# A fused spectral and attention kernel: who multiplies the key cubes, and in which order four engines are called

## The chip, the cores and the metric

The program runs on one core of a Trainium2 chip. Its engines are TensorE (PE), VectorE (DVE), ScalarE (ACT), GpSimd (POOL) and SyncE (SP), which issues DMAs. The time is the device time in microseconds, the median of a few runs. A profile is one further execution; its times are on the trace's own clock from the span's start.

## The reference

Each of 32 images (128 channels of 56 x 56, float32) passes four layers. Cut to what matters here, the fourth is:

```python
x = x + conv3x3_depthwise(x); x = x + ffn(x)          # "f": front half
# attention over 8 x 8 windows of 7 x 7 tokens
q = relu(xw @ wq.T) + eps; k = relu(xw @ wk.T + pos) + eps; v = xw @ wv.T
q, k = focus(q), focus(k)     # t**3 / norm(t**3) * norm(t)
z = 1 / (q . sum(k) + eps);  y = q (k^T v) z;  y = y + depthwise5x5(v);  x = x + proj(y)
x = x + conv3x3_depthwise(x); x = x + ffn(x)          # "b": back half
```

The layers before it take an image's sums and maximum, drop a box around the maximum, and twice go to a spectrum, find its peaks, scale it and come back ("spectral layers"). `focus` is where the cubes come from: k**3, with the norms of k and of k**3.

## The kernel before

Everything is written by hand, engine by engine, with semaphores. One `step_(i)` of each compute engine works on four images at once: the attention and the back half of image i (`att`), the front half of i + 1 (`mid`), the spectral layers of i + 2 (`front`), the maximum and sums of i + 3 (`pre`). The text of `step_` is the order of the engine's queue; no scheduler stands behind it, and every engine works through its queue in order, waiting at semaphores.

An image is cut into 8 bands of 8 windows (r = 0 to 7), four pairs of windows to a band. For each band:

- PE `project_keys(r)` (L1774) into PSUM; DVE `add_position` (L1175) and `relu_keys` (L1179) make `k1`; ACT `key_squares` (L574) makes `k2` = k1 squared and the sums; then the product `k3 = k2 * k1`, 128 x 512, in two buffers: in the kernel before, GpSimd's `cubes_and_residual` (L437). ACT `key_sixths` (L586) squares `k3`; DVE `key_reciprocals`, `key_variance`; ACT `scale_keys` (L596); PE `keys_values` (L1818); ACT `take_kv`; PE `attend` (L1830); DVE `denominators` (L1209), `normalizers`, `take_y` (L1220). `add_position(r + 1)` waits for `k3(r)`.
- Queries go the same way; their cubes (`query_cubes`, L1186) are made by DVE already.
- GpSimd also copies the band of the residual into `x5p` (L438), behind each cube, and issues the four stores of a finished image (L443).

The rest of DVE's queue lies between these: `expand_add` (L1137) adds the spectral result of image i + 1, `tap_f` (L1152) and `tap_b` (L1249) are the taps of the two depthwise convolutions (4 chunks of 8 taps each on 128 x 784 elements; each tap needs the one before it of its chunk), `box`/`drop` (L1038, L1046), `attn_add` (L1236), `ffn_add_f`, `ffn_add_b` (L1260), and the search for peaks in the spectrum (`peaks`, L1068 to L1115, first stage `es`), followed by `scale_spectra` (L1124). The second `scale_spectra` of image i + 2 releases PE `inverse`, `inverse_rows` (L1722, L1730), a round trip of the maps through DRAM by SP (L394, L399), and with it PE `expand` (L1741) and DVE `expand_add` of the next step.

Of the kernel before, what the change touches and what calls it, by code (L numbers as in the profile page):

```python
# [148 lines left out]
def build(nc, ios, offs, n_img):  # L149
# [6 lines left out]
    with ctx:  # L156
# [260 lines left out]
        def _(pool):  # L417
# [28 lines left out]
            def step_(i):  # L446
                for r in range(NB):
                    cubes_and_residual(i, r)
# [11 lines left out]
        def _(act):  # L460
# [180 lines left out]
            def step_(i, att, mid, front, pre):  # L641
                j = i + 2
                if mid:
                    conv_init_f(i + 1, 0)
                if att:
                    key_sixths(i, 0)
                    take_queries(i, 1)
                    query_sixths(i, 0)
# [3 lines left out]
                    spread_values(i, 0)  # L652
                    take_queries(i, 2)
                    take_values(i, 0)
                    key_sixths(i, 1)
                if mid:
                    conv_init_f(i + 1, 1)
                if att:
                    spread_values(i, 1)
                    take_values(i, 1)  # L660
                    query_sixths(i, 1)
                    take_kv(i, 0)
                if mid:
                    conv_init_f(i + 1, 2)
                if att:
                    query_eps(i, 0)
                    key_squares(i, 2)
                    scale_keys(i, 1)
                    query_squares(i, 2)
                    spread_values(i, 2)  # L670
                    take_values(i, 2)
                    key_sixths(i, 2)
                if mid:
                    relu_f(i + 1, 0)
                    conv_init_f(i + 1, 3)
                if att:
                    query_eps(i, 1)
                    query_sixths(i, 2)
                    take_queries(i, 3)
                    take_kv(i, 1)  # L680
                    key_squares(i, 3)
                    spread_values(i, 3)
                    scale_keys(i, 2)
                    query_squares(i, 3)
                    key_sixths(i, 3)
                    query_eps(i, 2)
                    query_sixths(i, 3)
                    take_queries(i, 4)
                    take_kv(i, 2)
                if mid:  # L690
                    relu_f(i + 1, 1)
                if att:
                    query_squares(i, 4)
                    key_squares(i, 4)
                    query_sixths(i, 4)
                    take_values(i, 3)
                    scale_keys(i, 3)
                    key_sixths(i, 4)
                    take_queries(i, 5)
                    spread_values(i, 4)  # L700
                    query_eps(i, 3)
                if mid:
                    relu_f(i + 1, 2)
                if att:
                    take_kv(i, 3)
                if front:
                    hidden(j)
                if att:
                    query_squares(i, 5)
                    key_squares(i, 5)  # L710
                    take_values(i, 4)
                    scale_keys(i, 4)
                    key_sixths(i, 5)
                    query_sixths(i, 5)
                    spread_values(i, 5)
                    take_queries(i, 6)
                if mid:
                    relu_f(i + 1, 3)
                if att:
                    take_kv(i, 4)  # L720
                    take_values(i, 5)
                    query_squares(i, 6)
                    key_squares(i, 6)
                    query_eps(i, 4)
                    scale_keys(i, 5)
                    query_sixths(i, 6)
                    key_sixths(i, 6)
                    take_kv(i, 5)
                    query_eps(i, 5)
                    take_queries(i, 7)  # L730
                    spread_values(i, 6)
                    take_values(i, 6)
                if mid:
                    relu_f(i + 1, 4)
                if att:
                    query_squares(i, 7)
                    scale_keys(i, 6)
                    key_squares(i, 7)
                if mid:
                    relu_f(i + 1, 5)  # L740
                if att:
                    take_kv(i, 6)
                    query_sixths(i, 7)
                    key_sixths(i, 7)
                    spread_values(i, 7)
                    query_eps(i, 6)
                    take_values(i, 7)
# [8 lines left out]
                if att:  # L756
# [5 lines left out]
                    take_yT(i, 4)  # L762
                if front:
                    take_projection(j, 0)
                    take_projection(j, 1)
                if att:
                    conv_init_b(i, 1)
                if front:
                    take_projection(j, 2)
                if att:  # L770
                    take_yT(i, 5)
# [5 lines left out]
                if pre:  # L777
                    sums(i + 3, 0)
                if front:
                    magnitudes(j, 0)  # L780
# [3 lines left out]
                if att:  # L784
                    take_yT(i, 6)
                    take_yT(i, 7)
                    relu_b(i, 0)
                if pre:
                    sums(i + 3, 1)
                if att:  # L790
                    conv_init_b(i, 2)
# [1357 lines left out]
```

## Time and profile before

| | |
|---|---|
| median of 3 runs | 5093.27 us (5092.66 to 5100.4) |
| profiled execution | 5108.89 us, span 5106.8 us |
| busy: PE, DVE, ACT, POOL | 89%, 89%, 63%, 13% of the span |
| GpSimd's cubes (L437) | 256, 368.5 us busy, mean 1440 ns |
| GpSimd's copies (L438) | 256, 235.4 us busy, mean 919 ns |

Busy time is the union of an engine's instructions. An instruction's duration in the trace overlaps the start of the next, so that what one costs its engine is the distance from its start to the next one's.

### The profile page before, as it was taken

To read this page: it belongs to the slowest core of one execution; us is meant where nothing else is said; L and a number is where in the kernel's file an instruction comes from.
4 is the path that set the end of the run, shared out by engine and by line. 5 is a ranking of instruction groups with operands and counts; after the bars stand their busy time and mean duration, and the time that the engine had idled before them with its cause. 6 is when DMAs were issued, how large, how long until landed. Compare 5 with 4: busy or idle time off the path is not lost.

```text
span 5106.8 us, 129587 instructions
## 1 busy us (share of the span) xinstructions
PE 4542.1 (89%) x50448; PEld 3225.3 (63%) x50448; DVE 4533.4 (89%) x9092; ACT 3197.6 (63%) x9735; POOL 677.7 (13%) x656
## 2 busy tenths in 40 slices
PE   4699999999999999999999989999989999988987
PEld 4466666666666666666666666666666666666655
DVE  4699999999999999999999999899999999999875
ACT  1266666566665566666577666566666667675555
POOL 1011111111111011111011111011111111111111
PEclk8799999999999999999999999999999999999998
DMA  1000011100011100010100010100011100101000
GB/s 58 20 21 27 20 33 33 33 21 27 20 33 33 33 16 32 21 33 33 33 17 31 20 33 33 33 16 32 21 33 33 33 24 24 33 21 33 20 14 14
DMA packets 83850, 140.19 MB, mean 27 GB/s; under 512 B 65953, under 2 KB 66579, under 8 KB 78995
## 3 DMA queue, kind: packets, MB, share of 16 engines
q1 hardware_dynamic: 73004, 80.52, 5.3%
q0 software_dynamic: 10240, 51.39, 2.5%
q8 instruction: 405, 6.64, 0.5%
q14 instruction: 201, 1.65, 0.1%
HBM read 67.64 MB, written 64.23 MB: 26 GB/s over the span
## 4 chain that ended last, share of the span: by engine, by line
PE 48%; DVE 32%; issue 7%; ACT 7%; DMA 3%; POOL 1%; SPq 1%; DVEq 0%; ACTq 0%; POOLq 0%
DVE yz L1249 8%; DVE work L1152 8%; PE FB L1762 5%; PE FB L1671 4%; PE FB L1754 4%; PE BM L1803 4%; PE QY L1861 3%; PE KV L1774 3%; PE KV L1844 2%; PE QY L1844 2%; PE FB L1714 2%; PE BM L1784 2%; PE FB L1741 2%; PE KV L1854 2%; DVE i L983 2%
## 5 line engine op out<-in xcount | busy, mean ns | idle before, releaser
L1152 DVE SCALAR_TENSOR_TENSOR work<-x2p,wts,work 128x784 f32<-128x784 f32 x1024 | 1081.2, 1061 | 9.5 <-ACT work L539 0.7
L1249 DVE SCALAR_TENSOR_TENSOR yz<-x5p,wts,yz 128x784 f32<-128x784 f32 x1024 | 1052.9, 1031 | 36.5 <-ACT yz L629 23.0
L437 POOL TENSOR_TENSOR k<-k 128x512 f32<-128x512 f32 x256 | 368.5, 1440 | 1752.7 <-ACT k L574 1431.0
L1884 PE MATMUL QY<-hid_b,wts 128*128 128x392 f32 x1024 | 389.3, 508 | 47.2 <-DVE x5p L1236 33.8
L443 POOL DMA_DIRECT2D out_dram<-yz x128 | 70.5, 551 | 2672.0 <-DVE yz L1260 2664.3
L1762 PE MATMUL FB<-hid_f,wts 128*128 128x392 f32 x1024 | 414.3, 529 | 6.5 <-DVE x4w L1166 3.0
L1754 PE MATMUL FB<-work,wts 128*128 128x392 f32 x1024 | 398.6, 512 | 12.5 <-DVE x2p L1137 9.8
L574 ACT ACTIVATE k<-k 128x128 f32<-128x128 f32 x1024 | 302.3, 301 | 141.8 <-DVE k L1179 135.0
L547 ACT ACTIVATE hid_f<-FB,b,wts 128x392 f32<-128x392 f32 x512 | 321.4, 677 | 83.3 <-PE FB L1754 75.0
L596 ACT ACTIVATE k<-k,kst 128x128 f32<-128x128 f32 x1024 | 327.3, 390 | 8.3
L1791 PE MATMUL KV<-wts,x4w 128*128 128x128 f32 x2048 | 296.8, 289 | 39.9 <-ACT vk L566 39.9
L1803 PEld LDWEIGHTS BM<-onecol,q 128*64 128x64 f32 x8192 | 266.9, 139 | 103.3 <-issue 53.3
L1774 PEld LDWEIGHTS KV<-wts,x4w 128*128 128x128 f32 x2048 | 265.0, 198 | 99.6 <-issue 83.1
L1884 PEld LDWEIGHTS QY<-hid_b,wts 128*128 128x128 f32 x1024 | 176.8, 190 | 225.8 <-ACT hid_b L638 81.5
L1791 PEld LDWEIGHTS KV<-wts,x4w 128*128 128x128 f32 x2048 | 259.9, 195 | 87.4 <-ACT vk L566 60.5
L1803 PE MATMUL BM<-onecol,q 128*64 128x1 f32 x8192 | 286.0, 199 | 31.9 <-ACT q L554 29.9
L638 ACT ACTIVATE hid_b<-KV,b,wts 128x392 f32<-128x392 f32 x256 | 171.0, 677 | 224.8 <-PE KV L1874 224.8
L1774 PE MATMUL KV<-wts,x4w 128*128 128x128 f32 x2048 | 299.9, 291 | 2.4 <-DVE k L1175 2.4
L586 ACT ACTIVATE k<-k 128x128 f32<-128x128 f32 x1024 | 300.1, 297 | 0.6 <-POOL k L437 0.6
L623 ACT ACTIVATE yT<-KV,wts 128x392 f32<-128x392 f32 x256 | 139.5, 584 | 253.4 <-PE KV L1854 250.0
L1818 PEld LDWEIGHTS QY<-vk,k 64*64 64x64 f32 x8192 | 147.1, 132 | 225.7 <-issue 221.8
L1818 PE MATMUL QY<-vk,k 64*64 64x66 f32 x8192 | 180.2, 224 | 106.6 <-DVE yz L1220 61.6
(239 smaller groups left out, 10221.1 us busy)
## 6 DMA issues: line engine op xcount, KB each, us to landing
img<-in_x_dram SPq DMA_DIRECT2D x32, 1568.0 KB, 6.8
out_dram<-yz POOLq DMA_DIRECT2D x128, 392.0 KB, 2.6
maps_dram<-xe_sb SPq DMA_DIRECT2D x128, 98.0 KB
scr<-maps_dram SPq DMA_DIRECT2D x256, 49.0 KB, 2.0
tabs<-in_tabs_dram SPq DMA_DIRECT2D x1, 1891.0 KB
wts<-in_wts_dram SPq DMA_DIRECT2D x1, 817.5 KB
img<-in_sel_dram SPq DMA_DIRECT2D x1, 306.2 KB
rows<-in_rows_dram SPq DMA_DIRECT2D x3, 64.0 KB
```

The costliest lines, as they stand in the source:

```text
L437: nc.gpsimd.tensor_tensor(k3[:, r % 2, :, :], k2[:, :, :], k1[:, :, :], ALU.mult).then_inc(k3_ready, 1)
L547: A(hid_f[:, j, :], F[j][:, 0:BPIX], ACT.Relu, scale=wat["f0_s1"][:, j:j + 1], bias=b1[:, j:j + 1]).then_inc(hf_ready, 1)
L596: last = A(k3[:, r % 2, p, :], k3[:, r % 2, p, :], ACT.Copy, scale=kst[:, 3, p:p + 1])
L1152: ins = V.scalar_tensor_tensor(d, x2v[:, c * CROW + dy:(c + 1) * CROW + dy, dx:dx + W], wat["dw0"][:, taps[k]:taps[k] + 1], d, ALU.mult, A ...
L1249: ins = V.scalar_tensor_tensor(d, x5v[:, c * CROW + dy:(c + 1) * CROW + dy, dx:dx + W], wat["dw1"][:, taps[k]:taps[k] + 1], d, ALU.mult, A ...
L1754: M(F[j][:, 0:BPIX], wat["f0w1"][:, j * C:(j + 1) * C], work[:, r * BPIX:(r + 1) * BPIX], start=True, stop=True).then_inc(hf_ps, 1)
L1762: ins = M(F[2][:, 0:BPIX], wat["f0w2"][:, j * C:(j + 1) * C], hid_f[:, j, :], start=(j == 0), stop=(j == 1))
L1774: ins = M(KV0[:, p * C:(p + 1) * C], x4w[:, w:w + 2, :].rearrange("p a b -> p (a b)"), wat["wkv"][:, 0:C], start=True, stop=True)
L1791: ins = M(KV1[:, p * C:(p + 1) * C], x4w[:, w:w + 2, :].rearrange("p a b -> p (a b)"), wat["wkv"][:, C:2 * C], start=True, stop=True)
L1803: ins = M(BM[e, at:at + 1], t[:, w, :], onecol[:, :], start=True, stop=True)
L1818: ins = M(kvq[d, w % 2, p, :], k3[e, r % 2, p, d], vk[e, r % 2, p, :, h, :], start=True, stop=True)
L1884: ins = M((BY, BQ)[r % 2][:, 0:BPIX], wat["f1w2"][:, j * C:(j + 1) * C], hid_b[:, r % 2, j, :], start=(j == 0), stop=(j == 1))
```

## The change

The product `k3 = k2 * k1` moves from GpSimd's queue to VectorE's (`key_cubes`, with the same waits), and GpSimd's loop is left with the copy of the residual, which waits for the front half and the previous image's last convolution alone. `box` waits for the image before also at its first two chunks. The orders in `step_` of ScalarE, VectorE and TensorE are written anew; the calls in them are the same, apart from the eight `key_cubes`. At the step's boundary `key_squares(0)` and `query_squares(0)` of ScalarE, and `project_keys(0)`, `project_queries(0)` and `expand(0)` to `expand(4)` of TensorE, stand at the head of a step instead of the end of the one before. SP's queue is the same.

```diff
-            def cubes_and_residual(i, r):
+            def residual(i, r):
                 if r == 0 and not first(i):
                     pool.wait_ge(x6_ready, i * NCH)
                 pool.wait_ge(x4_ready, i * NB + r + 1)
-                pool.wait_ge(k2_ready, i * NB + r + 1)
-                if r >= 2 or not first(i):
-                    pool.wait_ge(kvv_ps, i * NB + r - 1)
-                nc.gpsimd.tensor_tensor(k3[:, r % 2, :, :], k2[:, :, :], k1[:, :, :], ALU.mult).then_inc(k3_ready, 1)
...
-                if c >= 2:
+                if c >= 2 or not first(i):
                     dve.wait_ge(x0_ready, i * NCH + c - 1)
...
+            def key_cubes(i, r):
+                dve.wait_ge(k2_ready, i * NB + r + 1)
+                if r >= 2 or not first(i):
+                    dve.wait_ge(kvv_ps, i * NB + r - 1)
+                V.tensor_tensor(k3[:, r % 2, :, :], k2[:, :, :], k1[:, :, :], ALU.mult).then_inc(k3_ready, 1)
```

VectorE at the head of a step, before: `x2p<-FB,x2p` is expand_add, `k1<-KV,pos` and `k1<-k1,epsrow` are add_position and relu_keys, `q3` the query cubes, `kst` and `qst` the statistics, `work` a tap.

```order
L1175 TENSOR_TENSOR k1<-KV,pos 128x512
L1179 SCALAR_TENSOR_TENSOR k1<-k1,epsrow 128x512
L1137 TENSOR_TENSOR x2p<-FB,x2p 128x7x56 x5
L1186 SCALAR_TENSOR_TENSOR q3<-q1,cols,q2 128x8x49
L1175 TENSOR_TENSOR k1<-KV,pos 128x512
L1179 SCALAR_TENSOR_TENSOR k1<-k1,epsrow 128x512
L1191 RECIPROCAL kst<-kst 128x4
L1195 TENSOR_TENSOR kst<-kst 128x4
L1152 SCALAR_TENSOR_TENSOR work<-x2p,wts,work 128x784
```

The same place of VectorE in the changed kernel (its lines are numbered otherwise); `k3<-k2,k1` is a key cube.

```order
L1170 TENSOR_TENSOR k1<-KV,pos 128x512
L1174 SCALAR_TENSOR_TENSOR k1<-k1,epsrow 128x512
L1132 TENSOR_TENSOR x2p<-FB,x2p 128x7x56 x2
L1181 TENSOR_TENSOR k3<-k2,k1 128x512
L1132 TENSOR_TENSOR x2p<-FB,x2p 128x7x56 x3
L1187 SCALAR_TENSOR_TENSOR q3<-q1,cols,q2 128x8x49
L1132 TENSOR_TENSOR x2p<-FB,x2p 128x7x56
L1192 RECIPROCAL kst<-kst 128x4
L1170 TENSOR_TENSOR k1<-KV,pos 128x512
L1147 SCALAR_TENSOR_TENSOR work<-x2p,wts,work 128x784
L1174 SCALAR_TENSOR_TENSOR k1<-k1,epsrow 128x512
L1196 TENSOR_TENSOR kst<-kst 128x4
```

The cube stands behind two expand_adds, and a tap now parts add_position from relu_keys, and relu_keys the two instructions on `kst`.

VectorE around the first copy of the spectrum's energies (`es`), before: `yz<-x5p,wts,yz` is a tap of the second convolution, `x5p<-QY,x5p` an attn_add, `pk` a stage of the peaks.

```order
L1051 TENSOR_TENSOR sq_sb<-sq_sb 112x232
L1249 SCALAR_TENSOR_TENSOR yz<-x5p,wts,yz 128x784
L1056 TENSOR_REDUCE wm<-mag_sb 112x29
L1058 TENSOR_TENSOR wm<-wm,tabs 112x29
L1249 SCALAR_TENSOR_TENSOR yz<-x5p,wts,yz 128x784 x4
L1068 COPY es<-FB 112x93
L1236 TENSOR_TENSOR x5p<-QY,x5p 128x8x7x7
L1070 TENSOR_TENSOR pk<-es 112x90
L1236 TENSOR_TENSOR x5p<-QY,x5p 128x8x7x7
L1072 SCALAR_TENSOR_TENSOR pk,ps<-pk,es 112x90
```

The same place of VectorE in the changed kernel:

```order
L1046 TENSOR_TENSOR sq_sb<-sq_sb 112x232
L1250 SCALAR_TENSOR_TENSOR yz<-x5p,wts,yz 128x784
L1051 TENSOR_REDUCE wm<-mag_sb 112x29
L1053 TENSOR_TENSOR wm<-wm,tabs 112x29
L1250 SCALAR_TENSOR_TENSOR yz<-x5p,wts,yz 128x784
L1237 TENSOR_TENSOR x5p<-QY,x5p 128x8x7x7
L1250 SCALAR_TENSOR_TENSOR yz<-x5p,wts,yz 128x784 x2
L1237 TENSOR_TENSOR x5p<-QY,x5p 128x8x7x7
L1250 SCALAR_TENSOR_TENSOR yz<-x5p,wts,yz 128x784
L1063 COPY es<-FB 112x93
L1250 SCALAR_TENSOR_TENSOR yz<-x5p,wts,yz 128x784
L1065 TENSOR_TENSOR pk<-es 112x90
```

The two attn_adds have gone from behind the copy of `es` to between the taps ahead of it.

## Rows read from the trace of the kernel before

**Rows 1.** The page: span, and part 1, busy us, share and instructions.

```profile
span 5106.8 us, 129587 instructions
PE 4542.1 (89%) x50448; PEld 3225.3 (63%) x50448; DVE 4533.4 (89%) x9092; ACT 3197.6 (63%) x9735; POOL 677.7 (13%) x656
```

**Rows 2.** Stretch, length, busy PE PEld DVE ACT POOL, granted clock, DMA share, GB/s.

```profile
4225.80:4376.10 150.30, 137.51 (x1571) 97.72 (x1570) 140.83 (x283) 99.64 (x304) 21.00 (x20) 1.00 0.09 28
2092.00:2245.60 153.60, 140.55 (x1571) 99.69 (x1569) 140.90 (x284) 99.59 (x304) 21.01 (x20) 0.98 0.08 28
402.50:4679.40 4276.90, 3908.38 (x43961) 2774.31 (x43960) 3942.61 (x7898) 2791.09 (x8512) 582.61 (x560) 0.99 0.09 28
4831.40:5106.80 275.40, 215.08 (x2242) 147.18 (x2240) 184.12 (x319) 163.32 (x540) 37.10 (x40) 0.87 0.04 14
```

**Rows 3.** Timeline of VectorE, undisturbed step: start us, us, instruction, [idle before, releaser].

```profile
4225.77 2.61 DVE L1137 TENSOR_TENSOR x2p<-FB,x2p 128x392 f32<-128x392 f32 x5
...
4332.27 0.26 DVE L1068 COPY es<-FB 112x93 f32<-112x93 f32 x1 [0.20 <-PE FB L1714]
...
4363.46 0.64 DVE L1124 TENSOR_TENSOR spec<-spec,gain 112x464 f32<-112x464 f32 x1
4364.02 4.24 DVE L1249 SCALAR_TENSOR_TENSOR yz<-x5p,wts,yz 128x784 f32<-128x784 f32 x4
...
4372.57 0.57 DVE L1260 TENSOR_TENSOR yz<-QY,yz 128x392 f32<-128x392 f32 x1 [3.36 <-PE QY L1884]
...
4376.11 2.14 DVE L1137 TENSOR_TENSOR x2p<-FB,x2p 128x392 f32<-128x392 f32 x4
```

**Rows 4.** The same step's chain of work at its tail: start us, us, what.

```profile
4364.15 1.79 PE FB L1722 x8
...
4369.31 2.26 DMA maps_dram<-xe_sb
...
4372.86 2.00 DMA scr<-maps_dram
```

**Rows 5.** VectorE's waits, 402.5 to 4679.4: total us, times, longest.

```profile
DVE yz L1260 <- PE QY L1884: 115.1, 56, 3.4
...
DVE es L1068 <- PE FB L1714: 13.8, 28, 1.8
```

**Rows 6.** VectorE's timeline, same step: pairs whose starts give prices.

```profile
4229.02 0.68 DVE L1175 TENSOR_TENSOR k<-KV,pos 128x512 f32<-128x512 f32 x1
4229.73 0.69 DVE L1179 SCALAR_TENSOR_TENSOR k<-k,epsrow 128x512 f32<-128x512 f32 x1
...
4238.27 1.03 DVE L1152 SCALAR_TENSOR_TENSOR work<-x2p,wts,work 128x784 f32<-128x784 f32 x1
4239.22 0.69 DVE L1179 SCALAR_TENSOR_TENSOR k<-k,epsrow 128x512 f32<-128x512 f32 x1
4239.82 3.05 DVE L1152 SCALAR_TENSOR_TENSOR work<-x2p,wts,work 128x784 f32<-128x784 f32 x3
```

**Rows 7.** VectorE beside GpSimd: timeline, groups of 28 steps, the copies' line (min/median/max).

```profile
4249.26 4.18 DVE L1152 SCALAR_TENSOR_TENSOR work<-x2p,wts,work 128x784 f32<-128x784 f32 x3
4251.34 1.27 POOL L437 TENSOR_TENSOR k<-k 128x512 f32<-128x512 f32 x1 [6.11 <-ACT k L574]
...
L1152 DVE SCALAR_TENSOR_TENSOR work<-x2p,wts,work 128x784 f32<-128x784 f32 x896 | 948.1, 1063 | 7.3 <-issue 0.3
L1249 DVE SCALAR_TENSOR_TENSOR yz<-x5p,wts,yz 128x784 f32<-128x784 f32 x896 | 921.3, 1031 | 30.9 <-ACT yz L629 19.7
...
L438 POOL COPY x5p<-x4w x256: 531/878/1370, 242.7 to 5031.8; 128x392 f32<-128x392 f32 x128
```

**Rows 8.** ScalarE: first and last of four key squares, and the group of relu_f.

```profile
4376.23 0.31 ACT L574 ACTIVATE k<-k 128x128 f32<-128x128 f32 x1 [4.30 <-DVE k L1179]
...
4377.32 0.19 ACT L574 ACTIVATION_READ_ACCUMULATOR k<-k 128x1 f32 x1
...
L547 ACT ACTIVATE hid_f<-FB,b,wts 128x392 f32<-128x392 f32 x512 | 321.4, 677 | 83.3 <-PE FB L1754 75.0 <-PE FB L1762 8.2
```

More of the change, by code:

```diff
@@ L1266, in step_ @@
                     expand_add(i + 1, 1)
+                if att:
+                    key_cubes(i, 0)
+                if mid:
                     expand_add(i + 1, 2)
@@ L1271, in step_ @@
                     query_cubes(i, 0)
+                if mid:
+                    expand_add(i + 1, 5)
+                if att:
+                    key_reciprocals(i, 0)
                     add_position(i, 1)
-                    relu_keys(i, 1)
-                    key_reciprocals(i, 0)
-                    key_variance(i, 0)
                 if mid:
@@ L1283, in step_ @@
                 if att:
-                    query_variance(i, 0)
+                    query_cubes(i, 1)
+                    key_cubes(i, 1)
                 if mid:
-                    expand_add(i + 1, 5)
-                    expand_add(i + 1, 6)
                     tap_f(i + 1, 2)
                 if att:
-                    add_position(i, 2)
+                    query_reciprocals(i, 0)
                 if mid:
@@ L1344, in step_ @@
                 if att:
-                    add_position(i, 4)
-                    relu_keys(i, 4)
+                    key_cubes(i, 3)
                 if mid:
@@ L1407, in step_ @@
                     tap_f(i + 1, 27)
+                    ffn_add_f(i + 1, 3)
+                if att:
+                    key_cubes(i, 6)
+                if mid:
                     tap_f(i + 1, 28)
@@ L1522, in step_ @@
                 if front:
-                    peaks(j, 0, 7)
+                    for s in range(6, 12):
+                        peaks(j, 0, s)
                 if att:
@@ L1526, in step_ @@
                 if front:
-                    peaks(j, 0, 8)
-                if att:
-                    ffn_add_b(i, 0)
-                if front:
-                    for s in range(9, 11):
+                    for s in range(12, 15):
                         peaks(j, 0, s)
@@ L1535, in step_ @@
                 if front:
-                    for s in range(11, 17):
-                        peaks(j, 0, s)
+                    peaks(j, 0, 15)
                 if att:
@@ L1558, in step_ @@
                 if front:
-                    peaks(j, 1, 0)
+                    for s in range(0, 2):
+                        peaks(j, 1, s)
+                if att:
+                    tap_b(i, 21)
+                if front:
+                    peaks(j, 1, 2)
                 if att:
@@ L1566, in step_ @@
                 if front:
-                    peaks(j, 1, 2)
-                if att:
-                    ffn_add_b(i, 2)
-                if front:
-                    for s in range(3, 8):
+                    for s in range(4, 6):
                         peaks(j, 1, s)
@@ L1575, in step_ @@
                 if front:
-                    for s in range(8, 10):
+                    for s in range(6, 8):
                         peaks(j, 1, s)
+                if att:
+                    ffn_add_b(i, 2)
+                if front:
+                    for s in range(8, 12):
+                        peaks(j, 1, s)
+                if att:
+                    ffn_add_b(i, 3)
+                if front:
+                    peaks(j, 1, 12)
                 if att:
@@ L1580, in step_ @@
                 if front:
[L1581 to L1586 removed]
+                    peaks(j, 1, 13)
                 if att:
@@ L1589, in step_ @@
                 if front:
-                    peaks(j, 1, 13)
+                    for s in range(14, 16):
+                        peaks(j, 1, s)
                 if att:
@@ L1597, in step_ @@
                 if front:
-                    for s in range(15, 17):
-                        peaks(j, 1, s)
                     scale_spectra(j, 1)
```

473 lines of the change are left out of this document (244 added, 229 removed).

## The prediction

> **What bounds the kernel now.** I read the page's busy line first [rows 1]: in a span of 5106.8 us TensorE and VectorE are both busy for 89%, ScalarE for 63%, GpSimd for 13%. Two engines that full cannot be read from shares, so the second view is the busy time by step. The kernel is a software pipeline, and 28 of its steps (402.5 to 4679.4 us) are alike: 4276.9 / 28 = 152.75 us each. Two single steps stand beside them [rows 2]. The step at 4225.8 takes 150.3 us with the granted clock at 1.00 throughout; the one at 2092.0 takes 153.6 with a mean of 0.98, so with short stretches at the lower level. VectorE's work is the same in both (140.8 and 140.9); what grows is its idle time.
>
> The third view is VectorE's timeline of the undisturbed step [rows 3], cut at three marks. A step begins with expand_add 0 (L1137, 4225.77). At 4332.27, 106.5 us on, `es` is copied from PSUM: the first spectral chain, which waited 0.20 for TensorE. At 4363.46, 137.7 us on, the second spectrum is scaled (L1124). The next step's expand_add comes at 4376.11, another 12.65 on. That last stretch is not VectorE's to set: the chain [rows 4] goes from the scaled spectrum over two TensorE stages (the first 1.79 us) and two DMAs of 2.26 and 2.00 us to the expand matmuls. In it VectorE has four taps and four sums to do and then waits, 3.36 us in one piece [rows 3]. Over the 28 steps this wait (L1260) is 115.1 / 28 = 4.1 us a step [rows 5], out of an idle total of (4276.9 - 3942.6) / 28 = 11.9 [rows 2]. So from the first mark to the scaled spectrum the order of VectorE's instructions fills the time, and a fixed 12.65 us follows. Whatever is added to VectorE ahead of the scaled spectrum lengthens the step, unless it takes the place of a wait.
>
> **The change, part by part.**
>
> Cubes added to VectorE. Eight `k2*k1` products of 128x512 a step. No such instruction is in the trace on VectorE; the nearest is relu_keys (L1179), the same size, also read from SBUF: 0.69 us long, and the next instruction starts 0.60 after it [rows 6]. Bounds are 0.60 and 0.69; I take 0.60, since successors overlap everywhere here. 8 x 0.60 = **+4.8 us**, all ahead of the scaled spectrum.
>
> Call order on VectorE. An instruction that needs its neighbour's result pays for standing right behind it: four taps in a row take 4.24 us, 1.06 each [rows 3], while a tap followed by other work is overtaken after 0.95 (4238.27 to 4239.22); relu_keys straight behind add_position starts 0.71 after it, a tap behind relu_keys, of the same size, 0.60 [rows 6]. Such neighbours of one step fall from 50 to 33 in the new order: nine tap pairs at 0.11, and among the small ones five reciprocal pairs, three add_position pairs and two normalizer pairs less at about 0.10 each, two pairs of peak stages more. That is 1.0 + 1.0 - 0.2 = **-1.8 us**; it could be as little as -1.0 where the new neighbour waits for something else.
>
> GpSimd's cubes removed. They hold VectorE up. At 4251.34 the cube starts on GpSimd, and three taps that ought to take 3.2 take 4.18 [rows 7]. Taken together: the first convolution's taps, beside which the cubes run, average 1063 ns, the second convolution's, of the same shape and without cubes beside them, 1031; 896 x 32 ns / 28 = 1.0 us a step [rows 7]. The copies that remain lose their pacing: nothing but the finished previous image holds them back, so the eight follow each other behind the fourth store, at the head of the step. Alone a copy takes 0.53 us [rows 7], so they last some 4.5 us, and VectorE does mostly sums out of PSUM there. Bounds: 1.0 gained, or up to 8 x 0.53 = 4.2 lost if each copy stopped VectorE once; I take **-1.0**, as the head of the step holds three instructions that read SBUF twice, and those few collisions are about offset by small ones on other lines that I left out.
>
> What the copies and the new `box` wait release or bind: the wait is on x0 of the image before, posted long before; nothing is queued behind it that it could stop. Cost 0. The expand matmuls and first projections, moved from the end of a step to the start of the next, keep their place in TensorE's stream; a projection of queries now precedes the first expand, but relu_keys ahead of expand_add ends only at the mark anyway. Cost 0; without that cover it would be the length of one 128x392 product on TensorE, under 1 us.
>
> New wait at key_cubes 0. VectorE now stands in order behind ScalarE's key squares, which take 4376.23 to 4377.5 [rows 8]. Two sums (0.95) lie between relu_keys and the cube, so it waits about **+0.5**, and three more expand sums are queued behind it. The other seven have 1.6 to 5.9 us of VectorE work in between by the new order; I count nothing for them.
>
> Waits that vanish. Two attention sums (0.47 each) now stand ahead of `es` instead of behind it: +0.95 before that mark, -0.95 after. VectorE comes later by the sum, so waits for TensorE ahead of `es` shrink: **-0.5** in the undisturbed step, whose `es` wait is 0.20.
>
> Sum for an undisturbed step: up to `es` 106.5 + 4.8 + 0.95 - 2.0 (the neighbours ahead of this mark) - 1.0 + 0.5 - 0.5 = 109.25; then 31.2 - 0.95 + 0.2 = 30.4 to the scaled spectrum; then 12.65. Together 152.3 against 150.3. But 150.3 is not the mean. The mean step has 2.4 us more, from the stretches at the lower clock, where TensorE reaches `es` late (up to 1.8 us of waiting there [rows 5]). With VectorE some 2.7 us later at `es` and TensorE itself held up only about 2 of these by its waits for VectorE, some of that lateness is covered. I put what is left of the 2.4 at 0.8: **153.1 against 152.75, +0.3 a step**, 28 x 0.3 = +8 us; the few steps before and after these 28 I count at nothing. So +8 on the profiled execution's 5108.89 (its span is 5106.8, 2.1 lie around it), which is 0.3% over the median of the runs, 5093.27. Carried over to the median: **5101 us**.
>
> In the trace three taps are stretched by a microsecond where GpSimd's cube runs [rows 7]. The Trainium skill, SBUF — State Buffer, section "SBUF: two separate sides", says that GpSimd and VectorE share a port pair as an exclusive lock, also for VectorE instructions with two SBUF inputs, and that the loser blocks until the other's instruction has ended. The trace agrees in that microsecond. By that rule the burst of copies would stop VectorE too; the second rival below prices it from rows.
>
> **Rivals.**
>
> VectorE waits for its own cubes (slower). Place: key_cubes 1 to 7 and the reciprocals 1.6 to 4.8 us of work behind them. ScalarE is in order too; a pair of `relu_f` (2 x 0.68 [rows 8]) ahead of the squares uses up most of the 1.6. It decides once ScalarE is more than 0.3 us behind at half of the cubes: four waits of about 1 us are +4 a step, 28 x 4 = 112 over the forecast: 5213. For it: the shortest distances are close to the 1.3 us that four squares take [rows 8]. Against it: ScalarE has a third of the step free.
>
> The burst of copies stops VectorE (slower). If each of the eight held an instruction up in full, 4.2 us would be lost where 1.0 is gained in the sum: 28 x 4.2 = 118: 5219. Against it: what stands there reads PSUM.
>
> The new order takes the waits away (faster). VectorE's idle time outside the 4.1 at the tail is 7.8 us a step, and the other rows of the view of waits, such as those on `es` [rows 5], are 5 of it. Were the new order to save 1.5 us more of them than I counted, and the lower clock to cost nothing in time, a step would come to 152.3 - 1.5 = 150.8: 28 x -1.95 = -55 instead of +8: 5038. For it: VectorE's net surplus of work is only 4.8 - 1.8 - 1.0 = 2 us. Against it: every wait removed must be one that VectorE, not TensorE, ends.
>
> **How the numbers follow.** The forecast, within 5065 and 5135, gets 0.46; the faster case 0.24; ScalarE's lateness 0.22; the burst 0.08. About 0.2% (10 us) is what a measurement here can tell from no change. Of the forecast's 0.46, 0.15 lie below 5083, 0.20 between, 0.11 above 5103. Faster: 0.15 + 0.23 = 0.38. Same: 0.21. Slower: 0.11 + 0.30 = 0.41. The range reaches into the cases of both signs: 5035 to 5190.
>
> **What would show it.** VectorE's busy time a step should rise by about 2 us (140.8 to 143), with 256 products of 600 to 690 ns. The first taps should average what the second's do, 1031. `es` should come at about 109 after the step's start, with hardly a wait; from there to the scaled spectrum 30.4; then 12.65 as before. Idle time ahead of key_cubes 0 should be about 0.5, ahead of the others near 0. GpSimd should show eight copies in a row at each step's head. The forecast is wrong if waits for ScalarE stand on the cubes' line in sum over 1 us a step, if the tail is no longer 12.65, or if TensorE sees more stretches at the lower clock because it waits longer.

## The result and the profile after

The changed kernel takes 5199.26 us (median, 5186.28 to 5208.98) against 5092.97 of the kernel before, a ratio of 1.0205 with a 95% interval of 1.0182 to 1.0229: 106 us slower, where 8 had been forecast and 5190 was the end of the range.

The page of the changed kernel, span and part 1, answers to [rows 1].

```profile
span 5203.0 us, 129614 instructions
PE 4599.5 (88%) x50448; PEld 3264.9 (63%) x50448; DVE 4603.3 (88%) x9348; ACT 3214.7 (62%) x9735; POOL 244.0 (5%) x400
```

Busy time by stretch, columns as in [rows 2]: a step, a longer one, and the 28 alike.

```profile
4147.10:4301.10 154.00, 139.84 (x1571) 99.53 (x1572) 143.03 (x292) 100.37 (x304) 7.04 (x13) 0.98 0.09 28
1806.60:1966.60 160.00, 144.37 (x1571) 102.23 (x1572) 143.02 (x290) 99.72 (x300) 6.08 (x12) 0.95 0.08 25
403.50:4769.60 4366.10, 3962.98 (x43961) 2812.38 (x43962) 4000.83 (x8122) 2806.63 (x8512) 195.39 (x337) 0.97 0.08 27
```

A step takes 4366.1 / 28 = 155.93 us, 3.18 more than before; 28 of them are 89 of the 96 us by which the span grew. VectorE's busy time is 4000.83 / 28 = 142.9, the 143 that was forecast. The row of 1806.60 has the same VectorE work as that of 4147.10 and lasts 6 us longer, at a lower granted clock: what varies is the clock again. By the trace's clock records none of the 28 steps is without time at the lower level, and it comes to 10.5 us a step; before it was 4.5, and in 10 of 28 steps no stretch began.

VectorE's timeline of the step at 4147.13, answering to [rows 3]: the first expand sums, key cube 0 with its wait, `es`, the second scaled spectrum, the tail with its wait, the next step.

```profile
4147.13 1.02 DVE L1132 TENSOR_TENSOR x2p<-FB,x2p 128x392 f32<-128x392 f32 x2
4148.55 1.03 DVE L1181 TENSOR_TENSOR k<-k 128x512 f32<-128x512 f32 x1 [0.40 <-ACT k L570]
...
4256.13 0.26 DVE L1063 COPY es<-FB 112x93 f32<-112x93 f32 x1 [0.34 <-PE FB L1739]
...
4288.25 0.63 DVE L1119 TENSOR_TENSOR spec<-spec,gain 112x464 f32<-112x464 f32 x1
...
4297.35 0.57 DVE L1261 TENSOR_TENSOR yz<-QY,yz 128x392 f32<-128x392 f32 x1 [3.36 <-PE QY L1909]
...
4301.08 1.03 DVE L1132 TENSOR_TENSOR x2p<-FB,x2p 128x392 f32<-128x392 f32 x2
```

`es` comes at +109.00 (109.25 forecast) and the tail takes 12.83 (12.65). Between them lie 32.1; in steps whose clock is full there it is 30.95 (30.4).

TensorE's waits and VectorE's in the 28 steps: total us, times, longest.

```profile
PE QY L1899 <- DVE yz L1261: 57.3, 28, 2.1
...
PE FB L1766 <- DVE x2p L1132: 24.9, 28, 1.0
...
DVE es L1063 <- PE FB L1739: 17.5, 55, 0.3
...
DVE k L1181 <- ACT k L570: 8.5, 22, 0.4
```

VectorE waits for its cubes' squares 8.5 / 28 = 0.3 us a step. TensorE waits in every step 2.05 us for an output sum (`ffn_add_b(1)`, L1261), which stands in VectorE's queue behind `where_maximum`, and 0.9 us at the step's head for the expand sums.

Busy time around two such waits of one step: ahead of a stretch, the stretch, the 2.05 us wait, the stretch behind it.

```profile
4452.00:4459.80 7.80, 6.81 (x37) 3.96 (x37) 6.29 (x12) 4.67 (x21) 5.37 (x9) 1.00 0.21 71
4459.92:4470.16 10.24, 9.55 (x67) 7.07 (x69) 8.14 (x15) 7.03 (x27) 0.00 (x0) 0.50 0.01 2
4586.95:4589.04 2.09, 0.04 (x2) 0.01 (x1) 2.09 (x6) 0.00 (x0) 0.00 (x0) 1.00 0.14 29
4589.62:4593.03 3.41, 3.41 (x7) 1.62 (x6) 3.08 (x13) 1.36 (x2) 0.20 (x1) 0.50 0.29 118
```

The granted clock is 1.00 in the 7.80 us and in the wait (2.4 GHz) and 0.50 in the stretches behind them (1.2 GHz), in which TensorE is busy for 9.55 of 10.24 and 3.41 of 3.41 us. The 7.80 us hold the end of one step and the head of the next, with one wait of 0.99 us for an expand sum.

### The profile page after: what moved, and what is told of

The parts are those of the page before. It is cut to its first block and busy times, and to the rows that moved or that the text cites. A ratio compares the mean times of both kernels' runs of the same rounds, so it can differ in the third digit from the quotient of the medians.

```text
span 5203.0 us, 129614 instructions
## 1 busy us (share of the span) xinstructions
PE 4599.5 (88%) x50448; PEld 3264.9 (63%) x50448; DVE 4603.3 (88%) x9348; ACT 3214.7 (62%) x9735; POOL 244.0 (5%) x400
## 5 line engine op out<-in xcount | busy, mean ns | idle before, releaser
L1147 DVE SCALAR_TENSOR_TENSOR work<-x2p,wts,work 128x784 f32<-128x784 f32 x1024 | 1049.3, 1025 | 1.0 <-ACT work L535 0.2
L1909 PE MATMUL QY<-hid_b,wts 128*128 128x392 f32 x1024 | 399.9, 520 | 55.4 <-ACT hid_b L634 50.1
L1787 PE MATMUL FB<-hid_f,wts 128*128 128x392 f32 x1024 | 403.4, 517 | 10.2 <-DVE x4w L1161 9.4
L1816 PE MATMUL KV<-wts,x4w 128*128 128x128 f32 x2048 | 320.3, 303 | 1.5
L1799 PEld LDWEIGHTS KV<-wts,x4w 128*128 128x128 f32 x2048 | 289.5, 213 | 47.8 <-issue 18.5
L1799 PE MATMUL KV<-wts,x4w 128*128 128x128 f32 x2048 | 314.9, 303 | 0.0
L1816 PEld LDWEIGHTS KV<-wts,x4w 128*128 128x128 f32 x2048 | 268.1, 204 | 56.4 <-issue 41.7
L1261 DVE TENSOR_TENSOR yz<-QY,yz 128x392 f32<-128x392 f32 x256 | 141.0, 561 | 156.7 <-PE QY L1909 156.7
L625 ACT ACTIVATE yz<-x5p,cols,wts 128x784 f32<-128x784 f32 x128 | 132.8, 1037 | 223.9 <-DVE x5p L1237 223.9
L634 ACT ACTIVATE hid_b<-QY,b,wts 128x392 f32<-128x392 f32 x128 | 86.4, 675 | 299.0 <-PE QY L1899 298.8
L1809 PE MATMUL BM<-x4w,wts 128*128 128x392 f32 x512 | 235.9, 543 | 34.9 <-DVE qst L1205 34.7
```

Source lines behind the costliest of these rows:

```text
L1147: ins = V.scalar_tensor_tensor(d, x2v[:, c * CROW + dy:(c + 1) * CROW + dy, dx:dx + W], wat["dw0"][:, taps[k]:taps[k] + 1], d, ALU.mult, A ...
L1787: ins = M(F[2][:, 0:BPIX], wat["f0w2"][:, j * C:(j + 1) * C], hid_f[:, j, :], start=(j == 0), stop=(j == 1))
L1799: ins = M(KV0[:, p * C:(p + 1) * C], x4w[:, w:w + 2, :].rearrange("p a b -> p (a b)"), wat["wkv"][:, 0:C], start=True, stop=True)
L1816: ins = M(KV1[:, p * C:(p + 1) * C], x4w[:, w:w + 2, :].rearrange("p a b -> p (a b)"), wat["wkv"][:, C:2 * C], start=True, stop=True)
L1909: ins = M((BY, BQ)[r % 2][:, 0:BPIX], wat["f1w2"][:, j * C:(j + 1) * C], hid_b[:, r % 2, j, :], start=(j == 0), stop=(j == 1))
```

## The experiments

The theory after this comparison, "clock": the new orders make TensorE wait longer, the granted clock falls more often, and the lateness is not covered. Rivals: the cubes themselves are the price, and the lower clock is a by-product.

All results, in the order of the sets; each ratio is to the kernel before in the run's own set, and "lower clock" is time at the lower level by the clock records, per step over the 28 alike. `quarter_cubes` and `quarter_old` leave out three quarters of each key cube, so they do not compute the reference's result.

| run | median us | ratio to before, 95% | step | lower clock | DVE busy a step |
|---|---|---|---|---|---|
| kernel before | 5092.97 | | 152.74 | 4.5 | 140.8 |
| changed kernel | 5199.26 | 1.0205 (1.0182 to 1.0229) | 155.93 | 10.5 | 142.9 |
| gp_cubes | 5284.46 | 1.0387 (1.0354 to 1.0419) | 158.07 | 11.5 | 142.9 |
| v_cubes | 5241.14 | 1.0302 (1.0271 to 1.0334) | 156.54 | 11.0 | 144.4 |
| after_fill | 5280.28 | 1.0374 (1.0339 to 1.0409) | 158.10 | 1.1 | 143.0 |
| before_fill | 5272.87 | 1.0362 (1.0332 to 1.0393) | 158.01 | 2.4 | 140.2 |
| after_snug | 5183.52 | 1.0161 (1.0132 to 1.0190) | 154.90 | 2.7 | 142.9 |
| before_snug | 5128.15 | 1.0074 (1.0043 to 1.0105) | 153.47 | 4.1 | 140.8 |
| v_cubes_snug | 5226.35 | 1.0262 (1.0224 to 1.0301) | 156.08 | 5.2 | 144.3 |
| sum_early | 5181.82 | 1.0161 (1.0133 to 1.0189) | 155.23 | 7.6 | 142.9 |
| quarter_cubes | 5166.52 | 1.0141 (1.0114 to 1.0168) | 154.84 | 6.6 | 140.0 |
| before_right | 5079.87 | 0.9973 (0.9952 to 0.9994) | 151.63 | 2.4 | 140.6 |
| sum_early_right | 5166.44 | 1.0159 (1.0125 to 1.0193) | 154.37 | 2.6 | 142.9 |
| paced_copies | 5203.23 | 1.0223 (1.0196 to 1.0251) | 155.46 | 7.2 | 144.0 |
| quarter_old | 5057.80 | 0.9941 (0.9921 to 0.9962) | 150.78 | 1.2 | 141.0 |
| before_more | 5063.88 | 0.9942 (0.9923 to 0.9961) | 151.29 | 1.5 | 140.6 |
| cube0_late | 5240.66 | 1.0296 (1.0278 to 1.0314) | 156.67 | 9.0 | 142.6 |
| both_moves | 5210.59 | 1.0231 (1.0209 to 1.0253) | 156.42 | 8.3 | 142.6 |

### The two halves of the change apart: gp_cubes, v_cubes

gp_cubes, the new orders with the cubes on GpSimd:

```diff
             def residual(i, r):
...
                 pool.wait_ge(x4_ready, i * NB + r + 1)
+                pool.wait_ge(k2_ready, i * NB + r + 1)
+                if r >= 2 or not first(i):
+                    pool.wait_ge(kvv_ps, i * NB + r - 1)
+                nc.gpsimd.tensor_tensor(k3[:, r % 2, :, :], k2[:, :, :], k1[:, :, :], ALU.mult).then_inc(k3_ready, 1)
...
-                    key_cubes(i, 0)
+                    pass
```

> The changed kernel in all its new call orders, but the eight key cubes of a step go back to GpSimd (the cube ahead of each copy, as before); VectorE keeps its order without them. Theory 'clock': the time is lost because TensorE, in the new orders, waits longer at a few places (1 us at the step's head, 2.05 us for the output sums near +133), after which the granted clock falls: 10.5 us a step at the lower level against 4.5 before. These waits stay, so the time stays near the changed kernel's: 5175 to 5210, mean granted clock 0.95 to 0.96. Rival 'cubes': VectorE's eight products are what costs, so VectorE's busy time falls by about 4 us a step and the time returns to 5090 to 5120.

v_cubes, the old orders with the cubes on VectorE, one example of eight places:

```diff
                     expand_add(i + 1, 2)
+                if att:
+                    key_cubes(i, 0)
+                if mid:
                     expand_add(i + 1, 3)
```

> The kernel before in all its old call orders, but VectorE makes the eight key cubes, each put where the trace of before shows the key squares just ended, and GpSimd keeps the copies alone. It prices the cubes without the orders. Theory 'clock': VectorE's work grows by 8 x 0.60 - 1.0 = 3.8 us a step; some of it fills VectorE's waits, so +1.5 to +3 a step, 5135 to 5175, with a mean granted clock near the 0.968 of before. Rival 'cubes': the cubes cost at least what the whole change does, so 5195 or more.

Both halves alone are slower than the whole, so they are no sum of independent parts. gp_cubes missed both forecasts: its clock fell about as expected (0.947), but 5284 is above either. v_cubes, with 5241, lies where the rival had it, and its clock is 0.949, not 0.968. gp_cubes does not show what the new orders cost without the cubes' work, as VectorE's busy time stays at 142.9 a step although eight products have left it: what it saves it loses beside GpSimd. The first taps over the whole run, gp_cubes and then the changed kernel (busy us, mean ns of one):

```profile
L1151 DVE SCALAR_TENSOR_TENSOR work<-x2p,wts,work 128x784 f32<-128x784 f32 x1024 | 1159.5, 1135 | 6.5 <-ACT work L539 5.6
```

```profile
L1147 DVE SCALAR_TENSOR_TENSOR work<-x2p,wts,work 128x784 f32<-128x784 f32 x1024 | 1049.3, 1025 | 1.0 <-ACT work L535 0.2
```

110 ns on each of 32 taps is 3.5 us a step, against 1.0 in the old orders [rows 7], and the query cubes rise from 621 to 790 ns, 1.4 us a step: what a cube on GpSimd takes from VectorE depends on what stands beside it. The Trainium skill, SBUF — State Buffer, section "SBUF: two separate sides", has the two engines lock each other out of a shared port pair, and the longer taps agree.

In v_cubes TensorE's order is the old one, and yet the stretches at the lower clock rise from 4.5 to 11.0 us a step. quarter_old, below, has the same calls in the same places with a quarter of each product, and 1.2 us: it is the work added to VectorE that brings them. TensorE's waits say how: over the 28 steps it waits 26.3 us for VectorE's `qst` in v_cubes (up to 1.3 at once) and 15.0 in quarter_old (up to 0.9), and 53.1 against 37.2 us for `take_y`.

### Idle matmuls in TensorE's waits: after_fill, before_fill, after_snug, before_snug, v_cubes_snug

```diff
+            def keep_busy(n, bank, free=None, at=0):
+                if free is not None:
+                    pe.wait_ge(free, at)
+                for _ in range(n):
+                    M(bank[:, 412:508], wat["wq"], wat["wq"][:, 0:96], start=True, stop=True)
...
+                    if att and mid:
+                        keep_busy(19, BM)
                     ffn_b_in(i, 3)
```

> The changed kernel with idle matmuls of 128x128 by 96 columns put on TensorE ahead of the five waits that stand just before the lower-clock stretches (10 ahead of the sixth expand, 6 ahead of query statistics 0, 6 and 5 ahead of the first ffn product and query statistics 1, 19 ahead of the fourth ffn product of the back half); they write PSUM columns that nobody reads and change no result. Theory 'clock': the granted clock rises to 0.985 or more and a step falls from 155.9 to about 151.5, so 5065 to 5100, faster than the changed kernel by over 100. Rival 'VectorE waits for its own inputs': TensorE's clock is a by-product, the waits are VectorE's and ScalarE's, and more work on TensorE gains nothing: 5190 to 5215.

> The kernel before with the same kind of idle matmuls ahead of eight of its own waits of TensorE (5 to 14 of them each), all ahead of or between its lower-clock stretches near +33 and +101 of a step. Theory 'clock': the lower clock costs this kernel 2.4 us a step (152.75 against 150.3 in steps without it), so 28 x 1.5 to 2.4 = 42 to 67 are to be had: 5025 to 5055, mean granted clock 0.985 or more. With after_fill this also says what the change is worth without the lower clock: +1 us a step by the undisturbed steps, so after_fill should be about 30 slower than this one. Rival 'by-product': 5085 to 5110.

Missed, both, theory and rival: the clock did rise (1.1 us a step left at the lower level in after_fill), and the time rose too. One such matmul took 0.223 us, over twice what I had counted, so 19 of them lasted 4.4 us in a wait of 2.05. The second set has them cut to the waits.

> The changed kernel with the same five groups of idle matmuls, cut to the waits they stand in: in the run with more of them each took 0.223 us (two records 0.11 apart), so 19 of them lasted 4.4 us in a wait of 2.05 and held TensorE up, while the lower clock fell from 10.5 to 1.1 us a step. Now 4, 2, 3, 3 and 8 (0.9, 0.45, 0.67, 0.67, 1.8 us). Theory 'clock': with the weak places half filled, most of the lower-clock stretches go and nothing is held up: 1 to 5 us a step at the lower level, a step of 151.5 to 153.5, 5070 to 5130. Rival 'by-product': the step stays at 155 or more, 5180 or more, at whatever clock.

> The kernel before with its eight groups of idle matmuls cut to the waits they stand in: 5, 4, 6, 2, 2, 2, 4 and 2 of them at 0.223 us. Theory 'clock': its lower-clock stretches (4.5 us a step) mostly go: 5035 to 5075. Rival 'by-product': 5090 or more.

> The old call orders with the cubes on VectorE (5241 without this) and the same eight groups of idle matmuls as the kernel before gets in this set. It says what the cubes cost in the old orders when TensorE keeps its clock: against the kernel before with the same matmuls by 'clock' +2.3 a step (the cleanest steps of the run without them take about 153.5 with one short stretch at the lower level), so about 65 more than that kernel, 5100 to 5150, with 1 to 4 us a step at the lower level instead of 11. If the cubes themselves cost what was measured (+150), it stays at 5220 to 5250.

after_snug: 10.5 us at the lower level become 2.7, but the step gets only 1.0 shorter, to 154.9, not the 151.5 to 153.5 expected, and 5184 is the rival's time. Of its 18 steps without a stretch half take 153.43, and the mean is 153.8, so the matmuls cost some 0.6 to 1.0 against the 152.8 derived below, and the rest is the stretches that are left. before_snug lost 33 us, as its rival had it: its matmuls missed the waits where its stretches begin. v_cubes_snug halves the stretches and gains only 15, the second of its two cases (5220 to 5250). In its steps without any the old orders with VectorE's cubes take 153.88, against 150.99 in the best of before_snug: at full clock the cubes cost 2.9 in the old orders, net of GpSimd's contention of 1.0, which is gone.

### One wait taken away: sum_early

```diff
                     tap_b(i, 20)
+                    ffn_add_b(i, 1)
                 if pre:
                     where_maximum(i + 3)
...
                     peaks(j, 1, 3)
-                if att:
-                    ffn_add_b(i, 1)
```

> The changed kernel with one VectorE call moved: the output sum 1 of the back half goes ahead of where_maximum (3.4 us) and of three peak stages and two taps, instead of behind them. TensorE's 2.05 us wait for it, which precedes the lower-clock stretch near +131 to +137 of a step in most steps, should be gone. Theory 'clock': that stretch goes (about a third of the 10.5 us a step), and the step gets shorter by 0.5 to 1.5: 5155 to 5185, mean granted clock 0.958 to 0.97. Rival: the wait is beside the path (the tail is set by the second scaled spectrum on VectorE), so nothing changes: 5195 to 5205.

As expected, at the upper end: 17 us faster than the changed kernel (the intervals of the two ratios just overlap), the lower clock at 7.6 us a step. The stretches that began between +131 and +135 in 13 of 28 steps are gone, so this wait brought them; four steps have one near +145 instead. Eight steps now have no stretch at all. The row of one, columns as above:

```profile
1969.50:2122.02 152.52, 137.29 (x1571) 97.19 (x1572) 142.83 (x291) 100.25 (x304) 7.02 (x13) 1.00 0.09 28
```

Two steps with the same two stretches (near +8.8 and +29) take 154.34 in the changed kernel and 154.09 here, so a step of the changed kernel at full clock is about 152.5 + 0.25 = 152.8 (an estimate from these rows): 2.4 more than the 150.3 of before. The averages of the steps wholly at full clock, 152.75 here (eight) and 150.7 before (nine), differ by about as much. Its mean of 155.93 is 3.2 above that; before, the mean was 2.4 above.

From a step's start to `es`, both at full clock: the kernel before, then sum_early.

```profile
4225.77:4332.27 106.50, 98.93 (x1415) 74.19 (x1414) 102.26 (x196) 81.84 (x276) 18.80 (x16) 1.00 0.06 20
```

```profile
1969.51:2078.51 109.00, 99.44 (x1418) 73.87 (x1419) 104.65 (x206) 81.88 (x274) 3.83 (x7) 1.00 0.05 19
```

TensorE's busy time up to `es` is almost the same (98.93, 99.44), its idle time is 7.57 and 9.56: of the 2.5 us by which `es` is later, 2.0 are waits of TensorE. Of the larger waits 2.1 us for VectorE's `take_y` and 1.3 for ScalarE's `vk` are gone; new are 1.3 for the first convolution's taps (L1147), 1.1 and 0.7 for ScalarE's `kbd` (L608) and `q` (L599), 1.0 for the expand sums (L1132) and 0.8 more for `qst` (L1205).

### Orders and cubes, two by two: quarter_cubes, quarter_old; and the copies

```diff
-                V.tensor_tensor(k3[:, r % 2, :, :], k2[:, :, :], k1[:, :, :], ALU.mult).then_inc(k3_ready, 1)
+                n = BP if first(i) and r < 2 else 1
+                V.tensor_tensor(k3[:, r % 2, 0:n, :], k2[:, 0:n, :], k1[:, 0:n, :], ALU.mult).then_inc(k3_ready, 1)
```

> The changed kernel with VectorE's key cube cut to the first of its four blocks (128x128 of 128x512), so three quarters of each cube are left out; every wait and every other instruction stays. It takes about 8 x 0.45 = 3.6 us of VectorE's work out of a step and leaves all orders. Theory 'lateness': VectorE's added work is what makes TensorE wait longer and so brings it to the lower clock; the step falls by that work's share of the 2.4 us that a step without lower-clock stretches is longer, and the stretches fall from 10.5 us towards 5: 151.5 to 153, 5080 to 5125. Rival 'TensorE's new order': its order brings the long waits whatever VectorE does, the stretches stay at 9 to 11 us a step and the time above 5140.

> The kernel before in its old orders, key cubes on VectorE, each cut to the first of its four blocks (three quarters of a cube are left out). With the full cubes this took 5241 in the old orders and 5199 in the new; the quarter took 5167 in the new. Theory 'the new orders have a floor of their own': in the old orders the cubes are the whole price, so with a quarter of them the step returns to the old one, 152.5 to 153.5, 5090 to 5125, below the 5167 of the new orders; the lower-clock stretches fall from 11 to 4 to 6 us a step. Rival 'old orders are worse with any cube on VectorE', as the wait for the squares stands in them: 5170 or more.

| median us | old orders | new orders |
|---|---|---|
| a quarter of each cube | 5057.8 | 5166.5 |
| full cubes on VectorE | 5241.1 | 5199.3 |

In the new orders the time is the rival's (above 5140), but its stretches are not: 6.6 us a step instead of 9 to 11. Three quarters of the cubes are worth 33 us there, less than "lateness" said. In the old orders they are worth 183, more than was expected: 5058 is below the range and below the kernel before. With a quarter the new orders are 109 us slower than the old. A step at full clock of each, quarter_cubes and quarter_old:

```profile
4274.49:4426.73 152.24, 137.19 (x1571) 97.21 (x1572) 139.93 (x291) 99.78 (x304) 6.53 (x13) 1.00 0.09 28
```

```profile
4026.12:4175.91 149.79, 137.55 (x1572) 97.78 (x1570) 141.00 (x292) 99.74 (x304) 6.60 (x13) 1.00 0.09 28
```

The new orders have less VectorE work (139.93 against 141.00) and the same TensorE work, and take 2.45 us longer. They have a floor near 152 that VectorE's work does not set; under it the full cubes nearly disappear (152.8 against 152.2). In the old orders the added work shows in full at the full clock: it is 144.4 - 141.0 = 3.4, and 153.88 of v_cubes_snug, less the 0.7 that idle matmuls cost before_snug (150.99 against 150.3), is 3.4 above 149.79 (an estimate). It shows once more through the clock.

The copies of GpSimd spread out as before the change:

```diff
                 pool.wait_ge(x4_ready, i * NB + r + 1)
+                pool.wait_ge(k2_ready, i * NB + r + 1)
                 nc.gpsimd.tensor_copy(x5v
```

> The changed kernel with each of GpSimd's eight copies waiting for the key squares of its index, as the cube ahead of it did before, so that they are spread over the step instead of following each other at its head. Theory: the row of copies costs VectorE only a few tenths of a microsecond a step (in the profile one of the eight copies is stretched to 1.0 us and the relu beside it to 0.88), so nothing changes: 5190 to 5210. Rival 'burst': the eight in a row hold VectorE up by 2 to 4 us a step: 5090 to 5145.

No change in time, as expected: the row of copies is not the reason. Spread out they hold VectorE up more, not less (its busy time is 144.0 a step against 142.9). In the profile of the changed kernel seven of them take 4.36 us at the step's head:

```profile
4146.58 4.36 POOL L434 COPY x5p<-x4w 128x392 f32<-128x392 f32 x7
```

### Where the clock falls: before_right, before_more, sum_early_right

```diff
+                    if att and mid:
+                        keep_busy(4, BM, qvar_ready, i * NB + 3)
                     keys_values(i, 2)
...
+                    if att and mid:
+                        keep_busy(3, F[2], x4_ready, (i + 1) * NB + 1)
                     query_statistics(i, 3)
```

> The kernel before with idle matmuls only where its lower-clock stretches begin (the last set had missed the waits at +29 and +31 of a step, which belong to key-value products 2 and query statistics 3): 4 and 3 there, 2 and 2 in the two waits of the spectral chain near +97 and +100, at 0.223 us each. Theory 'clock': the stretches at +33 and +101 go, 4.5 us a step become under 2, a step of 150.5 to 151.3: 5040 to 5065, faster than both kernels. Rival: the stretches move elsewhere or the matmuls cost what they save: 5085 to 5130.

> The kernel before with the idle matmuls of the last such run (5080) and two more groups, 4 and 3, in TensorE's waits of 1.28 and 1.18 at +10 and +13 of a step, where four of 28 steps still had a stretch of 13.65 us at the lower clock that cost 4.7 each. Theory 'clock': these go as well, 0.7 a step: 5055 to 5075. Rival: TensorE is held up by what is added, 5080 or more.

> The changed kernel with the output sum moved ahead (5182 so) and idle matmuls in its four remaining weak places: 4 ahead of the sixth expand, 2 and 3 ahead of query statistics 0 and 1, 6 ahead of the second inverse. The steps of that run without lower-clock stretches take 152.5. Theory 'clock': nearly all steps come near that, 152.6 to 153.5, so 5105 to 5135, with 0 to 3 us a step at the lower level; what is then left against the kernel before is the work alone. Rival 'by-product': 5165 or more.

In the kernel before the idle matmuls at the right places pay: 5079.9 (above the range expected, as four stretches of 13.65 us remained, three near +11 and one near +1) and, with the waits at +10 and +13 filled too, 5063.9, about half a per cent under the kernel before (ratio 0.9942). The stretches fall to 1.5 us a step and the step to 151.29, with no work removed. Of the kernels that compute everything this is the fastest here. Its busy times over 4236.0 us, the length of its 28 steps, from 6.7 us ahead of the first:

```profile
395.00:4631.00 4236.00, 3991.70 (x44969) 2874.71 (x44968) 3937.11 (x7896) 2790.98 (x8513) 585.20 (x560) 1.00 0.09 28
```

sum_early_right missed: the stretches fall to 2.6 us a step, but its steps without one take 153.15, and 5166, the rival's number, is what the new orders come to when most of the lower clock is gone. That is 73 us over the kernel before of its set, of which some 18 are the idle matmuls (28 x (153.15 - 152.52), an estimate): the theory "clock" gives only a part of the lateness.

### Two waits of the new orders: cube0_late, both_moves

```diff
-                if att:
-                    key_cubes(i, 0)
                 if mid:
                     expand_add(i + 1, 2)
                     expand_add(i + 1, 3)
                     expand_add(i + 1, 4)
                 if att:
+                    key_cubes(i, 0)
                     query_cubes(i, 0)
```

> The changed kernel with one VectorE call moved: key cube 0 goes behind the expand sums 2 to 4 instead of ahead of them. In the profile it waits for ScalarE's squares at the step's head, and TensorE then waits 1.0 us at +3 of a step for the expand sums queued behind it, just before the lower-clock stretch at +4 to +9. Theory 'the new order makes TensorE's waits': that 1.0 us goes, the stretch at +4 (10.24 us in a third of the steps) becomes rare, the step gets shorter by 0.3 to 1: 5170 to 5192. Rival: the key chain of the first block comes later by the 1.5 us of the three sums and holds up key-value products 0: 5200 or more.

> The changed kernel with both VectorE calls moved, key cube 0 behind the expand sums and output sum 1 ahead of where_maximum (the latter alone gave 5182). Theory: the two add up, 5150 to 5172, and what stays above the 5093 of before is the rest of the new orders. Rival: they overlap, as another weak place catches the lower clock instead: 5175 to 5190.

The rival's number came, with 41 us lost, but not at the place it named, the key-value products. TensorE's longest wait in cube0_late is now another (total us, times, longest):

```profile
PE BM L1827 <- ACT q L550: 84.4, 56, 2.5
```

That is 3.0 us a step, 1.2 in the changed kernel. ScalarE's queue has `key_sixths(0)`, which needs the cube, ahead of `take_queries(1)`: the cube's delay of three sums went through ScalarE's order to the query statistics. With sum_early's move added the time is 5211, 30 less than this and above both forecasts: the two give no gain together.

## Why the prediction was wrong

- **Cubes on VectorE, +4.8.** Nearly right as work. They last 716 ns on the mean (690 or less expected); v_cubes raises VectorE's busy time by 3.6, with GpSimd's contention of 1.0 gone.

```profile
L1181 DVE TENSOR_TENSOR k<-k 128x512 f32<-128x512 f32 x224 | 160.3, 716 | 8.5 <-ACT k L570 8.5
```

- **Call order, -1.8; GpSimd's cubes removed, -1.0.** Right in size: from v_cubes to the changed kernel VectorE's busy time falls by 144.4 - 142.9 = 1.5, and the first taps are down to 1025, below the second's [rows 7].
- **New wait at key_cubes 0, +0.5, nothing at the others.** Measured 0.3 a step on that line, so the rival "VectorE waits for its own cubes" is out; that its 5213 is close to the time is chance. The three expand sums behind it are part of what TensorE waits for at the head.
- **The copies and the `box` wait, 0.** Right: spreading the copies out gained nothing (paced_copies), so the rival "burst" is out, and `box` (L1033) has no idle time ahead of it in the 28 steps.
- **Waits that vanish.** VectorE's idle time rose, from 11.9 to (4366.1 - 4000.83) / 28 = 13.0 us a step, so the rival "the new order takes the waits away" is out too.
- **The undisturbed step, 152.3.** About 152.8 by the estimate above, with `es` at 109.0, 30.95 and 12.8. That the number is near is partly luck, as its reason is only half right: it was built on VectorE's work filling the time to the scaled spectrum. That holds in the old orders, where `quarter_old` gains the cubes in full. In the new ones VectorE waits 0.34 for TensorE at `es` in every step, and leaving out three quarters of the cubes gains about 0.5.
- **The orders beyond VectorE's own work, cost 0.** This failed: the prediction priced the moves of expand and projections on TensorE at 0 and the rest of TensorE's and ScalarE's new orders not at all. The new orders with a quarter of the cubes take 2.45 us more at full clock than the old, with no more work on TensorE or VectorE. Whether the moves that were named or other parts of the rewritten queues carry it stays open; of two waits that I took away, one gave 17 us and the other cost 41.
- **The lower clock, "I put what is left of the 2.4 at 0.8".** This is the step that failed by most: 3.2 instead of 0.8, 28 x 2.4 = 67 us. The argument was that a later VectorE covers TensorE's lateness, at an unchanged number of stretches. Cover is not shown. By the means a microsecond at the lower level costs less now (3.2 / 10.5 = 0.30, before 2.4 / 4.5 = 0.53), but steps with 13.65 us of it take 2.8 more than steps with 6.83 (156.8 and 154.1), and before, steps with 6.83 took 2.9 more than steps with none (153.6 and 150.7): 0.4 in both. What is shown is that the stretches more than doubled, as TensorE waits longer for a VectorE that has more to do (v_cubes) and in the new orders (the 2.05 us wait).
- **The steps before and after the 28, nothing.** 96 - 89 = 7 us.

Together 8 forecast, 67 for the clock, 28 x 0.45 = 13 for the full-clock step and 7 at the ends: 95 of the 96 us of span. The shares of the clock and of the full-clock step are estimates, as both rest on 152.8. Against the kernel before, rather than the forecast, the order is the other way round: of the 3.2 us a step some 2.4 are the full-clock step and 0.8 the lower clock. The forecast had 2.0 for the first and took 1.6 off for the second. That TensorE might see more lower-clock stretches stood among the signs that would prove the forecast wrong; it had no rival and no chance of its own.

## What to carry to other kernels

Where two engines are near 90%, price a change for both: work added to one became waiting of the other here, and as that was TensorE, its clock was part of the price. Price the orders too: with the same work, two of them differed by 2.45 us a step at full clock. So look at what TensorE does ahead of each lower-clock stretch in the profile before, and ask whether the change makes those waits longer. A call moved past an instruction on one queue moves everything that waits for it on the others, so try one move at a time: of two here, one gained 17 us and one lost 41.

## Not expected of the hardware

- A few idle matmuls, 0.223 us each, in waits of 0.7 to 1.6 us brought the time at the lower clock from 4.5 to 1.5 us a step and made a finished kernel faster: 5063.9 against 5088.1 in the same set.
- A stretch of 10.24 us at the lower clock followed 7.80 us in which TensorE was busy for 6.81: TensorE was far from idle ahead of this fall, and its longest wait there was 0.99 us.
- The same eight cubes on GpSimd took 1.0 us a step from VectorE's first taps in one order of calls and 3.5 in another.
